# Adding gathers in rank order, beside the last experts, in a mixture-of-experts layer

## What was changed

The combine block is gone. Each token's four slots are put in order of expert (rank 0 the lowest), and Pool gathers one rank of all 16 tiles at a time, with an indirect DMA that adds the rows to `acc`, which holds the shared expert's part. Rank 0 can only lie in experts 0 to 12, rank 1 in 0 to 13, rank 2 in 0 to 14: their gathers are issued in the routed block once the stores of that expert are done; those of rank 3 after all stores. Since the gathers add, the weight has to be in the rows: DVE multiplies it in with the activation, one weight per row of a slot (`slot_weight`). To have it there, each row of `xs` is 16 values longer and takes the token's 16 combine weights along in the scatter; SP reads those columns back when all scatters have landed, and Pool picks the expert's own by a mask, a product and halving sums. The ring of token tiles for the scatters has two places instead of three, and the results go back into `xs` instead of `y`. `x1` and `gb` are loaded by Pool's queue into the two raw weight buffers after the last splits. DVE has the rank computation and the masks to do in the shared block. `wo_loaded` has two semaphores instead of four.

```diff
--- before.py
+++ after.py
...
+XW = H + E
+ZW = XW // (2 * KC)
 NBUF = 3
-HZ = P // 2
...
-        ROW_RING = 3
+        ROW_RING = 2
...
+            for r in range(ROW_RING):
+                sp.wait_ge(placed[r], 16 * TOPK * len(range(r, NT, ROW_RING)))
+            for (first, mask), weights in zip(mask_parts, row_weights):
+                count = mask.shape[1]
+                sp.dma_start(weights, d["xs"][first * P:(first + count) * P, H:XW].rearrange("(s p) e -> p s e", p=P)
+                             ).then_inc(row_weights_loaded, 16)
...
                     pool.wait_ge(rows_loaded[i % ROW_RING], 16 * (i // ROW_RING))
+                    pool.wait_ge(placed[i % ROW_RING], 16 * TOPK * (i // ROW_RING))
+                if k == 0:
+                    nc.gpsimd.tensor_copy(rows[:, i % ROW_RING, H:XW], comb[:, i, :]).then_inc(weighted, 1)
+                    pool.wait_ge(weighted, i + 1)
                 nc.gpsimd.indirect_dma_start(
                     d["xs"], bass.IndirectOffsetOnAxis(ap=t["slot"][:, i, k:k + 1], axis=0),
                     rows[:, i % ROW_RING, :], None).then_inc(placed[i % ROW_RING], 16)
@@ -1285,7 +1309,7 @@
                 if k == TOPK - 1 and ROW_RING <= ahead_of < NT:
                     r = ahead_of % ROW_RING
                     pool.wait_ge(placed[r], 16 * TOPK * (ahead_of // ROW_RING))
-                    nc.gpsimd.dma_start(rows[:, r, :], d["h2_rows"][ahead_of * P:(ahead_of + 1) * P]).then_inc(
+                    nc.gpsimd.dma_start(rows[:, r, 0:H], d["h2_rows"][ahead_of * P:(ahead_of + 1) * P]).then_inc(
                         rows_loaded[r], 16)
...
+            pool.wait_ge(mask_ready, len(mask_parts))
+            pool.wait_ge(row_weights_loaded, 16 * len(mask_parts))
+            picks = 0
+            for (first, mask), weights in zip(mask_parts, row_weights):
+                nc.gpsimd.tensor_tensor(mask, mask, weights, ALU.mult).then_inc(pick_done, 1)
+                picks += 1
+                pool.wait_ge(pick_done, picks)
+                width = E // 2
+                while width > 1:
+                    nc.gpsimd.tensor_tensor(mask[:, :, 0:width], mask[:, :, 0:width], mask[:, :, width:2 * width],
+                                            ALU.add).then_inc(pick_done, 1)
+                    picks += 1
+                    pool.wait_ge(pick_done, picks)
+                    width //= 2
+                nc.gpsimd.tensor_tensor(t["slot_weight"][:, first:first + mask.shape[1]], mask[:, :, 0], mask[:, :, 1],
+                                        ALU.add).then_inc(pick_done, 1)
+                picks += 1
+            pool.wait_ge(pick_done, picks)
...
-                step(nc.vector.tensor_tensor(t["weights"][:, :, :], top[:, :, 0:TOPK],
-                                             wide(pinv[:, :], TOPK), ALU.mult))
+                step(nc.vector.tensor_tensor(comb, probs[:, :, :], member[:, :, :], ALU.mult))
+                step(nc.vector.tensor_tensor(comb, comb, wide(pinv[:, :]), ALU.mult))
...
+                for first, mask in mask_parts:
+                    count = mask.shape[1]
+                    nc.vector.tensor_tensor(mask, expert_ids[:, :].unsqueeze(1).to_broadcast([P, count, E]),
+                                            expert_f[:, first:first + count].unsqueeze(2).to_broadcast([P, count, E]),
+                                            ALU.is_equal).then_inc(mask_ready, 1)
...
+        gb = sb("gb", [P, B, H])
+        acc = t["acc"]
+        x1 = [r[:, 0:2 * TT * H].rearrange("p (b t n) -> p b t n", b=2, t=TT) for r in raw]
...
-                sp.dma_start(rows_in[:, par, :], d["xs"][bass.ds(j * P, P)]).then_inc(rows_loaded[par], 16)
+                sp.dma_start(rows_in[:, par, :], d["xs"][bass.ds(j * P, P), 0:H]).then_inc(rows_loaded[par], 16)
 
             def store(j, par):
                 hold(sp, y_ready, j + 1 + SEED, passed)
-                sp.dma_start(d["y"][bass.ds(j * P, P)], y[:, par, :]).then_inc(y_stored[par], 16)
+                sp.dma_start(d["xs"][bass.ds(j * P, P), 0:H], y[:, par, :]).then_inc(y_stored[par], 16)
...
+            for i in range(NT):
+                b = i // TT
+                sp.wait_ge(summed, 2 * i + 2)
+                sp.dma_start(tokens(d["out"], b)[:, i % TT, :], x1[b // 2][:, b % 2, i % TT, :]).then_inc(stored, 16)
+            sp.wait_ge(stored, 16 * NT)
...
-                    pool.wait_ge(w_lo_ready, (e + 1) * len(PIECES))
                     load(e + 2)
+                else:
+                    for b in range(2):
+                        nc.gpsimd.dma_start(x1[e % 2][:, b, :, :], tokens(d["x1"], e % 2 * 2 + b)).then_inc(x1_loaded, 16)
+                        nc.gpsimd.dma_start(gb[:, e % 2 * 2 + b, :], d["mod_rows"][e % 2 * 2 + b:e % 2 * 2 + b + 1, 1, :]
+                                            .to_broadcast([P, H])).then_inc(x1_loaded, 16)
+
+            def add_rows(i, rank, done):
+                nc.gpsimd.indirect_dma_start(
+                    acc[:, i, :], None, d["xs"],
+                    bass.IndirectOffsetOnAxis(ap=t["rank_slot"][:, i, rank:rank + 1], axis=0),
+                    compute_op=ALU.add).then_inc(done, 16)
+
+            for rank in range(TOPK - 1):
+
+                e = E - TOPK + rank
+                for par in range(2):
+                    count = pool.value_load(t["stores_done"][0:1, par, e:e + 1], min_val=0, max_val=SLOTS_ALL // 2 + 1)
+                    hold(pool, y_stored[par], count * 16 + SEED, passed)
+                if rank >= 1:
+                    pool.wait_ge(ranked, 16 * NT * rank)
+                for i in range(NT):
+                    add_rows(i, rank, ranked)
+            for par in range(2):
+                after(pool, y_stored[par], (LAST + 2 - par) // 2 * 16)
+            pool.wait_ge(ranked, 16 * NT * (TOPK - 1))
+            for i in range(NT):
+                if i >= R:
+                    pool.wait_ge(summed, 2 * (i - R) + 1)
+                add_rows(i, TOPK - 1, last_ranked[i % R])
...
-                nc.vector.tensor_tensor(act[:, 0:IM], silu[:, :], ps[:, U + 2 * par + 1, 0:IM], ALU.mult).then_inc(
-                    act_ready, 1)
+                nc.vector.scalar_tensor_tensor(act[:, 0:IM], ps[:, U + 2 * par + 1, 0:IM], t["slot_weight"][:, bass.ds(j, 1)],
+                                               silu[:, :], ALU.mult, ALU.mult).then_inc(act_ready, 1)
...
-def combine_block(nc, t, d):
...
-            for i in range(NT):
-                if i >= R:
-                    pool.wait_ge(summed, STEPS * (i - R) + TOPK)
-                for k in range(TOPK):
-                    nc.gpsimd.indirect_dma_start(
-                        yk[:, i % R, k, :], None, d["y"],
-                        bass.IndirectOffsetOnAxis(ap=t["slot"][:, i, k:k + 1], axis=0)).then_inc(y_in[i % R], 16)
-
-        @block.vector
-        def _(dve):
-            for i in range(NT):
-                if i % TT == 0:
-                    dve.wait_ge(loaded[i // TT % 2], 32 * (i // TT // 2 + 1))
-                dve.wait_ge(y_in[i % R], 16 * TOPK * (i // R + 1))
-                for k in range(TOPK):
-                    nc.vector.scalar_tensor_tensor(acc[:, i, :], yk[:, i % R, k, :], t["weights"][:, i, k:k + 1],
-                                                   acc[:, i, :], ALU.mult, ALU.add).then_inc(summed, 1)
-                    dve.wait_ge(summed, STEPS * i + k + 1)
-                nc.vector.tensor_tensor(acc[:, i, :], acc[:, i, :], gb[:, i // TT, :], ALU.mult).then_inc(summed, 1)
-                dve.wait_ge(summed, STEPS * i + TOPK + 1)
-                nc.vector.tensor_tensor(x1[:, i // TT, i % TT, :], x1[:, i // TT, i % TT, :], acc[:, i, :],
-                                        ALU.add).then_inc(summed, 1)
+                b = i // TT
+                dve.wait_ge(last_ranked[i % R], 16 * (i // R + 1))
+                nc.vector.tensor_tensor(acc[:, i, 0:H], acc[:, i, 0:H], gb[:, b, :], ALU.mult).then_inc(summed, 1)
+                dve.wait_ge(summed, 2 * i + 1)
+                out = x1[b // 2][:, b % 2, i % TT, :]
+                nc.vector.tensor_tensor(out, out, acc[:, i, 0:H], ALU.add).then_inc(summed, 1)
...
-        sb("acc", [P, NT, H])
+        sb("acc", [P, NT, XW])
         sb("shared_weight", [P, NT])
         sb("slot", [P, NT, TOPK], U32)
-        sb("weights", [P, NT, TOPK])
+        sb("rank_slot", [P, NT, TOPK], U32)
+        sb("slot_weight", [P, SLOTS_ALL])
...
-    "xs": ((XS_SLOTS * P, H), F32),
-    "y": ((SLOTS_ALL * P, H), F32),
+    "xs": ((XS_SLOTS * P, XW), F32),
```

More of the change, by code:

```diff
@@ L115, in setup_block @@
         up_loaded = [sem(f"up_loaded{half}") for half in range(2)]
-        wo_loaded = [sem(f"wo_loaded{quarter}") for quarter in range(NG)]
+        wo_loaded = [sem(f"wo_loaded{half}") for half in range(2)]
         rope_loaded = sem("rope_loaded")
@@ L148, in load_wo @@
                          d["wo"].rearrange("(h p) n -> p h n", p=HD)[:, first:first + HG, :]).then_inc(
```

(104 more changed lines are left out.)

## The program it belongs to

```python
probs = softmax(h @ router_w.T)                       # [2048, 16]
top_vals, top_idx = top_k(probs, 4)
top_vals = top_vals / maximum(top_vals.sum(-1), 1e-9)
comb = zeros((N, E)).at[arange(N)[:, None], top_idx].add(top_vals)
g = einsum('nh,ehi->eni', h, w_gate)                  # E=16, H=512, I=352
u = einsum('nh,ehi->eni', h, w_up)
y = einsum('eni,eih->enh', silu(g) * u, w_down)
routed = einsum('enh,ne->nh', y, comb)
shared = silu(h @ sh_gate) * (h @ sh_up) @ sh_down
out = x1 + gb * (routed + sigmoid(h @ sh_gate_w) * shared)
```

## The kernel as it stood

| | us |
|---|---|
| median of 3 runs | 2204.85 (2198.97 to 2205.78) |
| profiled execution, its time | 2206.4 |
| its span | 2204.4 |
| PE busy in the span | 1905.3 |
| DVE busy | 1145.0 |
| POOL busy | 695.9 |
| PE busy in 1500 to 2100 us | about 581 |
| PE busy in 2100 to 2204 us | 0.0 |
| DVE busy in 2100 to 2204 us | 69.5 |
| POOL busy in 2100 to 2204 us | 72.3 |

### Profiler output for the unedited kernel

The page is one execution under the profiler, slowest core; times in us unless marked ns, Lnnn a source line. Parts: engine busy times, 40 slices in busy tenths (PEclk is TensorE's granted clock), DMA queues, the critical chain, the costliest instruction groups (busy, mean ns, idle before and its releaser), DMA issues. The chain is left out here.

```text
span 2204.4 us, 33396 instructions
## 1 busy us (share of the span) xinstructions
PE 1905.3 (86%) x9908; PEld 1630.4 (74%) x9909; DVE 1145.0 (52%) x2875; ACT 622.5 (28%) x1444; POOL 695.9 (32%) x685
## 2 busy tenths in 40 slices
PE   5769996899869998799967999999899999999900
PEld 4358885788757886588856788887799999999900
DVE  2637775577647766477764644434322222222247
ACT  0224442344314433244421111111222222222200
POOL 1222123112131122212131055510755454540066
PEclk9879997899979999699988999999899999999955
DMA  8551013501162110711127033400643444422277
GB/s 266 185 152 37 29 41 105 144 30 36 37 184 63 36 48 10 218 37 36 41 72 271 29 139 120 154 32 6 230 156 122 152 157 157 157 76 76 72 246 239
DMA packets 169620, 242.53 MB, mean 110 GB/s; under 512 B 94297, under 2 KB 96217, under 8 KB 166830
## 3 DMA queue, kind: packets, MB, share of 16 engines
q1 hardware_dynamic: 147528, 163.60, 23.3%
q0 software_dynamic: 13296, 68.17, 8.7%
q10 hardware_dynamic: 8698, 9.51, 1.5%
HBM read 155.49 MB, written 85.75 MB: 109 GB/s over the span
## 5 line engine op out<-in xcount | busy, mean ns | idle before, releaser
L65 PE MATMUL ps_routed<-wt_hi,h_tile_hi 128*128 x632 | 211.7, 335 | 10.4 <-DVE h_tile_lo L1789 4.9
L592 POOL TENSOR_TENSOR qr_lo<-qr_full,qr_hi 128x512 fp32r<-128x512 f32 x64 | 83.3, 1301 | 398.5 <-DVE qr_hi L942 398.5
L67 PE MATMUL ps_routed<-wt_hi,h_tile_lo 128*128 x632 | 204.5, 324 | 0.0
L66 PE MATMUL ps_routed<-wt_lo,h_tile_hi 128*128 x632 | 204.4, 323 | 0.0
L651 ACT ACTIVATE pt_hi<-ps_attn 128x128 fp32r<-128x128 f32 (+3 forms) x256 | 111.0, 436 | 255.2 <-PE ps_attn L766 255.2
L657 ACT ACTIVATE probs<-ps_attn,nmx 128x128 f32<-128x128 f32 (+3 forms) x256 | 135.1, 528 | 150.1 <-DVE nmx L961 150.1
L608 POOL TENSOR_TENSOR xt<-xt,gated 128x512 f32<-128x512 f32 x64 | 82.3, 1286 | 261.3 <-DVE gated L1053 261.3
L1695 POOL TENSOR_TENSOR wt_lo<-raw,wt_hi 128x704 fp32r<-128x704 f32 (+1 forms) x105 | 156.5, 1522 | 0.0
L1796 DVE TENSOR_TENSOR act<-silu,ps_routed 128x352 f32<-128x352 f32 x79 | 41.2, 522 | 221.4 <-PE ps_routed L67 221.4
L958 DVE CUSTOM_DVE_ANT_0 ps_attn<-ps_attn,mask 128x128 f32<-128x128 f32 (+3 forms) x256 | 127.2, 497 | 52.3 <-PE ps_attn L67 46.9
L65 PE MATMUL ps_shared<-h_hi,gu_hi 128*128 128x512 f32 x352 | 137.8, 391 | 11.7 <-POOL gu_lo L1272 11.7
(11 more groups left out here) (253 smaller groups left out, 5125.0 us busy)
## 6 DMA issues: line engine op xcount, KB each, us to landing
raw<-in_w_exp POOLq DMA_DIRECT2D x14, 2176.0 KB, 8.9
head_w_in<-scratch_head_w SPq DMA_DIRECT2D x64, 384.0 KB, 3.0
scratch_xs<-zeros SPq DMA_DIRECT2D x4, 5120.0 KB, 27.4
rows_in<-scratch_xs SPq DMA_DIRECT2D x80, 256.0 KB, 2.6
scratch_y<-y SPq DMA_DIRECT2D x79, 256.0 KB, 2.0
wmod<-in_wmod ACTq DMA_DIRECT2D x6, 1024.0 KB, 8.1
scratch_head_w<-head_w SPq DMA_DIRECT2D x16, 384.0 KB, 2.7
xn<-in_x SPq DMA_DIRECT2D x5, 1024.0 KB, 6.6
```

What stands on the lines that cost most here:

```text
L65: nc.tensor.matmul(out, w_hi, x_hi, start=start, stop=False)
L66: nc.tensor.matmul(out, w_hi, x_lo, start=False, stop=False)
L67: return nc.tensor.matmul(out, w_lo, x_hi, start=False, stop=stop)
L592: nc.gpsimd.tensor_tensor(qr_lo[:, par, :], qr_full[:, :], r32(qr_hi[:, par, :]), ALU.subtract).then_inc(qr_lo_ready, 1)
```

## Timing with the edit

The edit cost 4.8% of the run time.

The changed kernel takes 2307.78 us (median of four runs, 2306.35 to 2308.73) where the kernel before takes 2202.83 us on the same chip: a ratio of 1.0477, with a 95% interval of 1.0457 to 1.0497. It is 105 us slower.

A forecast was written before the change was run, and what follows sets the result against it. The prediction took Pool's 64 gathers to bound the kernel's end: hiding 48 gives 2136 us instead of 2204, and with 3 us for adding gathers and 2 us for the shared block 2141 us, range 2124 to 2172 us.

The forecast's parts named there:

- the end of the kernel: After PE stops near 2100 us: Pool's 64 gathers bound it; 16 remaining would end the kernel near 2136 instead of 2204 us.
- the end of the shared block: Before the routed block: longer scatters, weight read-back and picking fit Pool's 37.9 us idle gap; 0 to 10 us, likeliest 2.
- everywhere else in the two blocks that change, PE is nearly always busy: Outside the kernel's end, in the two changed blocks: added Pool or DVE work costs only what outlasts PE.
- The 64 gathers at the end bound the kernel, and 48 can be hidden: Kernel's end, 2103.4 to 2197.4 us: 64 gathers about 1.4 us apiece; only 16 stay behind the last slot, 68 us less.
- the 3 us allowed for slower adding gathers: Kernel's end: allowance of 3 us because an adding gather may be slower than a plain one, which no row showed.
- The tail of 16 gathers: After the last store near 2102 us: about 1.5 us each, 24 us, landing 5, two DVE operations 1.4, store 3.7.
- The other 48 should be hidden: Routed block: ranks 0 to 2 need about 70 us of Pool, which is free from 1974 to 2100 us.
- DVE's additional work: In the changed blocks: DVE's extra work should hide behind PE; no size given.
- The way to the other side that was named: Kernel's end: adding gathers over 6 us each, last 16 taking 96 us; with late shared block 2225 us; slower overall 0.04.

## Looking back

### Why the prediction was wrong

The prediction was 2141 us, with 2124 to 2172 us as its range, and the kernel took 2307.78 us. The main cause lies in a stage that the prediction never looked at. It added up the end of the kernel and the end of the shared block, on the step "everywhere else in the two blocks that change, PE is nearly always busy". The change also touches the attention block, in its store of zeros: since rows of `xs` became 528 values long, the store that blanks `xs` there was cut in pieces of 264 bytes in place of 256. That store went from 27.4 to 76.9 us, four times over, and in the queue of SP, the engine that issues both, it stands ahead of the loads of head weights. PE waited 144.4 us for them, and the routed block began 147.8 us later. With the same bytes stored in pieces of 256 bytes and nothing else changed, the kernel took 2159.18 us, against 2202.83 to 2203.31 us of the kernel before. With the 264-byte pieces kept but the store issued by ACT on its own queue, PE's waits for head weights fell to 20.8 us and the time to 2183.1 us, in one run.

What the Trainium skill says bears on this in part. Its page "DMA: Bandwidth & Descriptors", under "Specifications", gives 512 bytes as the least transfer for full rate, with read-modify-write below it. The store was tried in pieces of 240, 256, 264 and 320 bytes, all below that, and yet 256 bytes ran at 290 GB/s and 264 bytes at about 81. The measurement decides: the two sizes that are multiples of 64 bytes were fast and the two others slow. The same page, under "How a descriptor splits into AXI transactions", splits a descriptor into transactions of 256 bytes and a leftover one, the first of them beginning at the multiple of 256 below the descriptor's start. By that, an estimate, a 256-byte piece here is one transaction, and a 320-byte and a 264-byte piece are two each, wherever they begin. The 320-byte pieces agree with it (1.88 ns a piece to the landing against 1.33 ns for 256 bytes), but the 264-byte pieces took 3.75 ns, twice as much for the same number.

Point by point:

- The 64 gathers at the end bound the kernel, and 48 can be hidden: right. From the last matmul to the end of the span it went from 104.9 to 44.1 us, 60.8 us less, where 68 were forecast, or 65 with the 3 us allowed for slower adding gathers.
- The tail of 16 gathers was sized by plain gathers. Forecast were 24 us for issuing them and 5 us for the last landing, 29 in all. It took 29.8 us from the first issue (2264.9 us) to the last (2294.7 us) and 7.4 us to the last landing, 37.2 in all, as an adding gather, of slightly longer rows, occupies Pool for 1.54 us or more and lands in 6.9 us, a plain one 1.13 and 4.6 us. The 3 us allowed for that should have been about 8.
- "The other 48 should be hidden", and DVE's additional work too: right for most of it, with 14.7 us overlooked in the routed block. With the blank store in pieces of 256 bytes the block had grown by 13.1 us; leaving out the 48 gathers took 4.6 us of that away, and leaving the weight out of DVE's product 7.7 us. That product now takes the weight as a third operand: it lasts 584 ns against 522 ns and begins 0.11 us later. By its busy time DVE could not hold PE up, yet each slot grew by 0.11 us.
- The end of the shared block was given 0 to 10 us, 2 in the likeliest case: it cost none. Pool had picked the weights 29.6 us before the block ended, and the last scatter came no later in the block than before.
- The way to the other side that was named, adding gathers of over 6 us each, did not happen: sixteen took 37.2 us.

So the prediction's terms together missed by 18 us (2141 us against 2159.18 us with the old piece size), mostly by the routed block, and the term that it left out, the blank store's pieces, was 148.6 us.

### What to carry to other kernels

When a change makes the rows of a DRAM tensor longer, look up every transfer that touches the tensor, in stages far from the change too, and see in what pieces it now moves and what stands behind it in its queue. A piece size derived from the row length (`XW // 8`) can go from 256 bytes to 264 without anyone choosing it; blanking across row ends in 256-byte pieces cost nothing and gave 148.6 us back. And of work put beside a stage that PE bounds, price the traffic and each additional operand on the engines that PE's next slot depends on, not only their busy time.

### What the runs showed of the hardware

- A store of zeros from SBUF to DRAM, 5280 KB, took 28.1 us in pieces of 256 bytes, 31.7 us in 320, 58.8 us in 240 and 76.9 us in 264. The fast sizes are multiples of 64 bytes, the slow ones of neither 64 nor 32.
- The loads that stood behind the slow store in SP's queue waited for it; the same store on ACT's queue took PE's waits from 144.4 to 20.8 us, with the store at 64.3 us and a time of 2183.1 us in place of 2307.78.
- An indirect gather that adds to its destination in SBUF occupied Pool for 1.54 us and landed in 6.9 us; a plain one of nearly the same bytes took 1.13 us (mean) and 4.6 us.
- A DVE product of 128x352 values took 522 ns, and 584 ns with a weight per row as its third operand; it then began 0.15 us after the matmul that it waits for, in place of 0.04 us.
